# Output norm of a transformer layer: last step placed behind the next tokens' addition, last 128 tokens stored in two halves

**Profiler page.** How to read it: one execution, slowest core, us unless ns; L and a number is a source line. 1 busy time by engine, 2 the same in 40 slices (tenths; PEclk the granted TensorE clock), 3 DMA queues, 4 the chain that set the end, 5 groups by cost and what they waited for, 6 DMA issues and landing times.

```text
span 630.4 us, 9271 instructions; the slowest of 8 cores (626.8 to 630.4 us)
## 1 busy us (share of the span) xinstructions
PE 595.7 (95%) x2776; PEld 272.0 (43%) x2832; DVE 429.3 (68%) x683; ACT 197.3 (31%) x368; POOL 372.5 (59%) x337
## 2 busy tenths in 40 slices
PE   3799999999979899999999999999999999999994
PEld 1244444455534344444444444444444444444441
DVE  1275933555867887777778777777777757886675
ACT  0244424466664222322322232232230013310243
POOL 9201999400002246999999998999813596614940
PEclk9999999999979999999999999999999999999998
DMA  8999261565410011133234224134431829875433
GB/s 99 162 168 268 97 224 35 194 206 191 146 51 0 2 67 68 35 126 121 78 120 154 72 94 154 53 112 137 162 129 56 312 101 307 294 248 184 170 134 135
DMA packets 28193, 86.07 MB, mean 137 GB/s; under 512 B 2416, under 2 KB 9584, under 8 KB 24816
## 3 DMA queue, kind: packets, MB, share of 16 engines
q1 hardware_dynamic: 19696, 54.54, 25.0%
q0 software_dynamic: 8448, 30.94, 19.3%
HBM read 60.82 MB, written 23.59 MB: 134 GB/s over the span
## 4 chain that ended last, share of the span: by engine, by line
PE 81%; DVE 5%; ACT 5%; issue 5%; DMA 3%; POOL 1%; DVEq 0%; ACTq 0%; POOLq 0%
PE P L530 45%; PE P L791 22%; PE P L294 8%; PE P L326 4%; DVE z L456 3%; DMA proj<-projT 3%; ACT junk L427 2%; PE P L258 1%; ACT lnst L428 1%; PE P L359 1%; PE P L438 1%; ACT lnst L430 0%; DVE xsum L185 0%; POOL xf L80 0%; DVE zh L736 0%
## 5 line engine op out<-in xcount | busy, mean ns | idle before, releaser
L530 PE MATMUL P<-x1t,ring 128*128 128x512 bf16 x751 | 181.9, 382 | 5.7 <-ACT ebuf L545 3.9
L185 POOL TENSOR_TENSOR ring<-ring 128x512 bf16<-128x512 bf16 x120 | 135.3, 1161 | 13.2 <-DMA ring<-wgu 9.4
L530 PE MATMUL P<-xsum,ring 128*128 128x512 bf16 x565 | 139.8, 381 | 2.5 <-DVE xsum L185 1.5
L530 PEld LDWEIGHTS P<-x1t,ring 128*128 128x128 bf16 x768 | 75.1, 98 | 96.4 <-issue 7.9
L587 POOL TENSOR_TENSOR hact<-wbuf,hact 128x512 bf16<-128x512 f32 x24 | 27.9, 1161 | 125.6 <-DVE wbuf L584 115.1
L185 POOL TENSOR_TENSOR stage<-stage 128x512 bf16<-128x512 bf16 x60 | 70.8, 1216 | 44.1 <-DMA stage<-wd 42.2
L530 PEld LDWEIGHTS P<-xsum,ring 128*128 128x128 bf16 x576 | 56.4, 98 | 71.0 <-issue 4.5
L791 PE MATMUL P<-tbuf,hact 128*128 128x512 bf16 x376 | 83.3, 379 | 0.4
L294 PE MATMUL P<-xf,proj 128*128 128x512 bf16 x252 | 59.8, 394 | 15.1 <-DMA proj<-projT 13.4
L791 PE MATMUL P<-tbuf,sbuf 128*128 128x512 bf16 x283 | 62.5, 379 | 0.3
L545 ACT ACTIVATE ebuf<-P 128x512 f32<-128x512 f32 x48 | 28.2, 588 | 97.8 <-PE P L530 97.8
(11 more groups left out here) (82 smaller groups left out, 683.0 us busy)
## 6 DMA issues: line engine op xcount, KB each, us to landing
tbuf<-t_hbm SPq DMA_DIRECT2D x14, 1536.0 KB, 8.1
ring<-wgu POOLq DMA_DIRECT2D x12, 1024.0 KB, 5.2
xtok_sb<-xtok SPq DMA_DIRECT2D x16, 512.0 KB, 4.0
t_hbm<-stage SPq DMA_DIRECT2D x8, 896.0 KB, 4.8
stage<-wd POOLq DMA_DIRECT2D x12, 512.0 KB, 3.7
xf<-xfm POOLq DMA_DIRECT2D x16, 256.0 KB, 25.6
x_hbm<-x1k SPq DMA_DIRECT2D x16, 256.0 KB, 2.0
xres<-x_hbm SPq DMA_DIRECT2D x16, 256.0 KB, 6.8
```

The costliest lines, as they stand in the source:

```text
L185: out[o] = (p.mark(eng, lambda e: e.tensor_tensor(view(o), view(i), view(j), op), *toks, *behind),)
L530: fn = lambda e, dk=dk, lhsT=lhsT, rhs=rhs: e.matmul(bank(b), lhsT, rhs, start=(start and dk == 0), stop=(stop and dk == 3), skip_group_ch ...
```

**Timings so far.**

- median of 3 runs: 633.85 us (633.03 to 634.0)
- the profiled execution's own time: 632.33 us
- its span on the slowest core: 630.4 us
- spans of the 8 cores: 626.8 to 630.4 us
- TensorE busy: 595.7 us (95%)
- VectorE busy: 429.3 us (68%)
- ScalarE busy: 197.3 us (31%)
- GpSimd busy: 372.5 us (59%)
- chain that ended last: PE 81%, DVE 5%, ACT 5%, issue 5%, DMA 3%

**Computes.**

```python
x = _layernorm(x + _L0_attn_ref(x, ...))   # exp features of x times exp features of the weights
x = _layernorm(x + _L0_ffn_ref(x, ...))

def _L0_ffn_ref(x, w_gate, w_up, w_down):  # weights are int8 values times 1/127
    gate = jnp.einsum('bsd,hd->bsh', x, wg)      # 1024 -> 3072
    up = jnp.einsum('bsd,hd->bsh', x, wu)
    h = silu(gate) * up
    return jnp.einsum('bsh,dh->bsd', h, wd)      # 3072 -> 1024

def _layernorm(x, axis=-1, eps=1e-5):
    m = jnp.mean(x, axis=axis, keepdims=True)
    v = jnp.var(x, axis=axis, keepdims=True)
    return (x - m) / jnp.sqrt(v + eps)
```

**Change tried.** The last step of `norm_out` (the application on VectorE and the store behind it) is no longer issued at once but put in a list. `flush(1)` after each group's `norm_out` issues what is in the list but for the newest entry, so the step of group `m` stands behind the addition and the statistics of group `m + 1`; with the fourth group `flush(0)` issues all that is left. This holds for both token rows and both passes. For the very last group (pass 1, row 1, `m` = 3) the step is two VectorE instructions of 128x512, each followed by a store of 256 KB, the first issued from the sync queue, the second from ScalarE's queue.

```diff
         z = zrow(pr, row, m)
-        t_o = p.mark("vector", lambda e: e.tensor_scalar(z, z, col(6), col(9), OP.add, OP.mult), t_r, *read)
         i = 8 * pr + 4 * row + m
-        st_out[pr, row, m] = p.dma("sync", f"st{row}{m}", out_h[i * 128:(i + 1) * 128, :].rearrange("p (c n) -> p c n", c=2), z, t_o)
+
+        def apply():
+            t_o = p.mark("vector", lambda e: e.tensor_scalar(z, z, col(6), col(9), OP.add, OP.mult), t_r, *read)
+            st_out[pr, row, m] = p.dma("sync", f"st{row}{m}", out_h[i * 128:(i + 1) * 128, :].rearrange(
+                "p (c n) -> p c n", c=2), z, t_o)
+
+        def apply_halves():
+            toks = []
+            for c in range(2):
+                t_o = p.mark("vector", lambda e, c=c: e.tensor_scalar(
+                    z[:, c, :], z[:, c, :], col(6), col(9), OP.add, OP.mult), t_r, *read)
+                toks.append(p.dma("sync" if c == 0 else "scalar", f"st{row}{m}_{c}",
+                                  out_h[i * 128:(i + 1) * 128, c * 512:(c + 1) * 512], z[:, c, :], t_o))
+            st_out[pr, row, m], st_out["end"] = toks
+
+        to_apply.append(apply_halves if (pr, row, m) == (1, 1, 3) else apply)
+
+    to_apply = []
+
+    def flush(n):
+        while len(to_apply) > n:
+            to_apply.pop(0)()
@@ down_evict, k == 7 @@
             norm_out(pr, 0, m, q[11], q["q12"], 1, 0, q[22])
+            flush(1 if m < 3 else 0)
```

**Forecast.** The prediction took VectorE's order in the last four additions to set the end; a compute gain of 1.7 us less 0.5 us for stores ends it 1.2 us earlier: 632.6 us, 8 times in 10 between 631.8 and 633.7.

**Outcome.** The edit hardly moved the run time (-0.22%).

The changed kernel takes 632.39 us (median of 18 runs) against 633.79 us before (18 runs). The ratio is 0.9978, with a 95% interval of 0.997 to 0.9986: 0.9 to 1.9 us less. The difference is clear of the noise and small.

The account below looks back on a forecast made before the run.

Parts of the forecast that it names:

- VectorE, not TensorE, sets the end: Last four additions of the down projection: they start 3.2 us apart against TensorE's 2.63 us per group, ending 1.7 us late.
- The last step fits into the gaps: Last block: deferred, the 0.81 us step fills the gap between additions, as addition and statistics keep VectorE only 1.47 us.
- Compute gains 1.7 us: End of the last block: the two halves end at about 624.8 and 625.2 us instead of 626.93.
- The stores take 0.5 us back: After the last step: the third group's 512 KB go right ahead of the halves; 1 MB takes 2.8 us, to 628.4.
- The second queue as a risk: Second half's store, issued from ScalarE: landing only after 9.5 us would give about 638.5 us; slower overall got 0.08.
- Elsewhere TensorE sets the pace and VectorE's order is hidden: Through nearly all of the down projection's last blocks, VectorE's order is hidden behind TensorE; it matters in the last four additions.

**Why the prediction was right.**

The forecast was 632.6 us, and the time is 632.39 us. It gave 0.43 to faster by over 0.2% and slightly more, 0.49, to within 0.2%; the measured 0.22%, with an interval of 0.14 to 0.30%, lies on that boundary, so on which side it fell says little. What was right is the mechanism and its two terms. The main cause of the gain is VectorE's order in the last block product. Before, the last addition started 2.01 us behind TensorE's last matmul, because within the block each addition stood behind the last step of the group before it, which waited 0.84 us for ScalarE. With that step behind the next addition, it starts 0.18 us behind. Both are read from the traces. With the deferral alone, and one store of 512 KB at the end, the span ends 7.21 us behind TensorE's last matmul, as with the whole change (7.24; before 8.60). All distances here are medians over the eight cores of one profiled execution.

Point by point:

- VectorE, not TensorE, sets the end: right. The additions went from 3.2 us apart on average to 2.59, TensorE's pace, and the last one's distance to TensorE shrank by 1.83 us (forecast 1.7).
- The last step fits into the gaps: right. It runs 0.81 us between the statistics of one group and the next addition, and the next addition is not held up.
- Compute gains 1.7 us: 1.63 us measured (5.13 to 3.50 us behind TensorE). The forecast took each half of the last step for 0.4 us, but two instructions of 128x512 took 1.00 us and one of 128x1024 0.81: with one, the last step ends 3.31 us behind TensorE, so the halves themselves delay it by 0.19 us.
- The stores take 0.5 us back: right in direction, and the net is 0.27 us (last step to end of span, 3.47 us before, 3.74 after). The forecast let the third group's step end 2.6 us behind TensorE, data start 1.2 us later, and 1 MB take 2.8 us, so it would be through at 6.6. On the slowest core the step ended at 2.39, the data started 1.2 us later and were through at about 6.4; the 0.2 us came from the last addition, which started 0.18 us behind TensorE and not 0.3, and from the shorter stretch behind it. But the net hides two larger terms that I did not split. In a run that left out the third group's store, last step to end is 2.74 us, 0.7 less than before: that is what splitting the store would give. The 512 KB ahead cost 1.0 us, which eats the splitting and 0.27 us more. Splitting alone, without deferral, agrees: 2.65 us from last step to end, and an end about 0.6 us earlier.
- The second queue as a risk (the last half landing only 9.5 us after its issue, and a time of 638.5 us): it did not come true. The half from ScalarE's queue landed 3.5 us after its issue, the one from the sync queue 3.7. The Trainium skill, DMA: Bandwidth & Descriptors, section "Issuing engines are not separate DMA queues", says that DMAs of all issuing engines interleave on the same 16 DMA engines and that a second issuer saves only issue time. By that rule the second queue can't carry the data sooner; the trace agrees. The DMA share is 1.0 at 375 to 391 GB/s while 1 MB leaves. On the slowest core the packets of the two halves were under way together, each half for 1.2 us and 0.3 us apart, where a half in the run without the 512 KB ahead needed 0.8 us. And the end stands at the same place (7.21 us behind TensorE) with one store from one queue.
- Elsewhere TensorE sets the pace and VectorE's order is hidden: right as far as can be seen. With the deferral confined to the last block the ratio is 0.9968 (0.9953 to 0.9983), and the end stands 7.34 us behind TensorE.

The sum of the forecast was 1.7 - 0.5 = 1.2 us. The traces give 1.63 - 0.27 = 1.36 us, and the times 1.4 us (0.9 to 1.9).

**What to carry to other kernels.**

Where an engine works in order, a step that waits for another engine should stand behind work that is ready. At the end of a kernel this can be worth as much as the last work item falls behind the bottleneck engine (here 1.83 us, of which 1.36 reached the end); in the middle it may be worth nothing, as in the three other norm sequences here. As compute at the end gets denser, the stores behind it crowd: once they left back to back, splitting the last one over two queues brought nothing, while taking 512 KB out from ahead of it brought 1.0 us. So the next gain is to be sought in fewer bytes at the end, or in the same bytes leaving earlier; the latter wasn't tried. A change of 0.2% is read from a distance within the trace (bottleneck's last instruction to end of span) rather than from the span, which differed by 4 us between the cores of one execution.

**What the runs showed of the hardware.**

- The cost of the 512 KB ahead was 1.0 us at the end, twice what I had expected. Without that store ahead the halves of 256 KB landed in 2.1 to 2.7 us on all eight cores, and behind it in 3.3 to 3.7 us. The Trainium skill, DMA: Bandwidth & Descriptors, section "Anatomy of one DMA — SWDGE (gpsimd) path", gives about 2.0 us fixed plus the bytes at 436 GB/s for one DMA issued from GpSimd; by that page 256 KB would be an estimated 2.6 us. These stores were issued from the sync queue and ScalarE's, and without the store ahead most came in a little below it.
- With the halves alone, two of eight cores ended 0.6 us later than the others, 8.6 against 7.9 to 8.0 us behind TensorE, with the same instructions at the same distances. Packets of one of the two last stores took up to 0.22 to 0.23 us there and at most 0.09 us on the six others. No run explains why.
